# Second cross attention of a gated two-layer model: head pairs on alternating row and column tiles

**Profiler page.** The page is one execution under the profiler, slowest core; times in us unless marked ns, Lnnn a source line. Parts: engine busy times, 40 slices in busy tenths (PEclk is TensorE's granted clock), DMA queues, the critical chain, the costliest instruction groups (busy, mean ns, idle before and its releaser), DMA issues.

```text
span 3369.8 us, 37590 instructions
## 1 busy us (share of the span) xinstructions
PE 2895.5 (86%) x11940; PEld 1805.0 (54%) x11940; DVE 1542.0 (46%) x3299; ACT 1134.9 (34%) x2132; POOL 705.4 (21%) x551
## 2 busy tenths in 40 slices
PE   5466777777679999889999999998999999999885
PEld 2443433333334444368667876775566666666542
DVE  7849999999711011122223222221333444333566
ACT  1014433433321221024323442331444444444452
POOL 2414656556541112210000000000022200000002
PEclk9557888888789999969999999999999999999898
DMA  4000000010130000110000000001111000000001
GB/s 148 0 30 29 29 29 29 29 35 8 63 116 6 6 9 11 58 50 1 1 0 0 0 0 0 0 0 59 52 50 44 6 15 15 15 15 0 0 0 44
DMA packets 39648, 84.43 MB, mean 25 GB/s; under 512 B 3848, under 2 KB 14728, under 8 KB 38520
## 3 DMA queue, kind: packets, MB, share of 16 engines
q1 hardware_dynamic: 39544, 83.21, 7.3%
HBM read 79.53 MB, written 3.67 MB: 25 GB/s over the span
## 4 chain that ended last, share of the span: by engine, by line
PE 67%; issue 15%; DVE 13%; ACT 2%; POOL 1%; DVEq 1%; DMA 1%; SPq 0%; POOLq 0%; ACTq 0%
PE psum L1523 7%; PE psum L1636 7%; PE psum L1625 6%; PE psum L1510 6%; PE psum L1786 5%; PE psum L1718 5%; PE psum L1774 4%; PE psum L1739 4%; PE psum L1706 3%; PE psum L1564 3%; DVE arena L1890 3%; PE psum L1587 2%; PE psum L1687 2%; PE psum L1573 2%; PE psum L1612 2%
## 5 line engine op out<-in xcount | busy, mean ns | idle before, releaser
L2290 DVE CUSTOM_DVE_ANT_0 arena<-psum,arena 112x750 f32<-112x750 f32 x128 | 120.3, 940 | 423.2 <-PE psum L1786 422.0
L1113 ACT ACTIVATE arena<-psum 128x448 f32<-128x448 f32 (+3 forms) x176 | 74.6, 447 | 474.8 <-PE psum L1680 277.1
L1523 PE MATMUL psum<-arena 128*112 128x512 f32 x512 | 224.0, 598 | 0.7 <-ACT arena L1088 0.7
L1636 PE MATMUL psum<-arena 128*112 128x512 f32 x512 | 223.2, 594 | 0.6 <-ACT arena L1113 0.6
L949 ACT ACTIVATE arena<-psum 112x512 f32<-112x512 f32 (+4 forms) x192 | 101.1, 560 | 310.0 <-PE psum L1448 97.6
L1625 PE MATMUL psum<-arena 128*128 128x224 f32 x1024 | 203.2, 357 | 0.0
L1625 PEld LDWEIGHTS psum<-arena 128*128 128x128 f32 x1024 | 192.8, 191 | 8.5 <-issue 8.2
L1510 PE MATMUL psum<-arena 128*128 128x448 f32 x512 | 193.2, 539 | 0.8 <-ACT arena L1080 0.8
L2105 DVE TENSOR_TENSOR arena<-psum,X 112x512 f32<-112x512 f32 x16 | 11.1, 692 | 378.4 <-PE psum L1523 378.4
L1786 PE MATMUL psum<-arena 64*112 64x375 f32 x512 | 181.7, 497 | 0.6 <-ACT arena L1222 0.6
L860 POOL TENSOR_TENSOR arena<-mvt 112x2 f32<-112x2 f32 x8 | 1.6, 195 | 833.4 <-DVE mvt L2223 833.4
(11 more groups left out here) (261 smaller groups left out, 5426.8 us busy)
## 6 DMA issues: line engine op xcount, KB each, us to landing
arena<-in_ctxT SPq DMA_DIRECT2D x16, 1125.0 KB, 5.5
arena<-in_ctx SPq DMA_DIRECT2D x8, 1125.0 KB
arena<-in_L_xattn_W SPq DMA_DIRECT2D x1, 4096.0 KB, 12.4
arena<-in_L_ffn_up_wT SPq DMA_DIRECT2D x1, 4096.0 KB, 12.4
arena<-in_L_ffn_down_wT SPq DMA_DIRECT2D x1, 4096.0 KB, 13.2
X<-in_x SPq DMA_DIRECT2D x4, 896.0 KB, 9.4
arena<-in_L_xattn_W SPq DMA_DIRECT2D x1, 3584.0 KB, 12.5
arena<-in_x SPq DMA_DIRECT2D x16, 224.0 KB, 2.5
```

Source lines behind the costliest of these rows:

```text
L1523: mm = pe.matmul(psum[0:TP, 4 + t % 2, :], gT[:, k, t * TP:(t + 1) * TP], w2[:, k, :], start=k == 0, stop=k == KH - 1)
L1636: mm = pe.matmul(psum[0:TP, bank, :], gTb[:, k, t * TP:(t + 1) * TP], wd0[:, k, :], start=k == 0, stop=k == KH - 1)
L2290: V.tensor_tensor_reduce(Pc[:, u % 4, :].rearrange("p (g m) -> p g m", g=2), psum[0:TP, 2 * (u % 2):2 * (u % 2) + 2, 0:GH], maskc.rearrang ...
```

**Starting point.**

| What | Value |
| --- | --- |
| Runs | 3366.64, 3372.2 and 3372.97 us, median 3372.2 |
| Span of the profiled execution | 3369.8 us |
| TensorE busy, whole span | 2895.5 us (86%) |
| VectorE, ScalarE, GpSimd busy, whole span | 1542.0, 1134.9, 705.4 us |
| 2800 to 2900 us: TensorE, VectorE, ScalarE busy | 99.75, 38.42, 43.88 of 100 us |
| 2800 to 2900 us: granted TensorE clock | 1.00 |
| GpSimd, last step of one weight's rounding (128x5632), mean | 14.473 us |

**Task.**

```python
def _L1_xattn_ref(x, context, mask, W_q, W_k, W_v, W_o, b_o):
    q = (x @ W_q).reshape(b, n, HEADS, DIM_HEAD)         # b 8, n 224, HEADS 8, DIM_HEAD 64
    k = (context @ W_k).reshape(b, j, HEADS, DIM_HEAD)   # j 750
    v = (context @ W_v).reshape(b, j, HEADS, DIM_HEAD)
    sim = jnp.einsum('bihd,bjhd->bhij', q, k) * scale
    sim = jnp.where(mask[:, None, None, :], sim, max_neg)
    attn = jax.nn.softmax(sim, axis=-1)
    out = jnp.einsum('bhij,bjhd->bihd', attn, v).reshape(b, n, INNER)
    return out @ W_o + b_o

x = x + tanh(g_xattn[0]) * first_cross_attention(layernorm(x), ...)
x = x + tanh(g_ffn[0]) * first_block(layernorm(x), ...)           # self attention, experts
x = x + tanh(g_xattn[1]) * _L1_xattn_ref(layernorm(x), ctx, mask, ...)
x = x + tanh(g_ffn[1]) * second_ffn(layernorm(x), ...)            # gate, up and down, weights rounded to 8 bits
```

**Modification.** A unit pair is now two neighbouring heads of one half of the rows: its four score products alternate between the array's upper and lower 64 rows and fill all four score banks. Twelve transposes turn the pair through three banks, shared with the projections. A head pair's value product takes both halves at once (224 columns) and alternates between the two 64-column halves of the array. ScalarE's scaling of the 112x750 probabilities is gone: VectorE takes the reciprocals of the sums, spread over 64 columns a head, TensorE turns them, ScalarE copies them to memory, and VectorE multiplies the value product by them as it empties the bank. The output's gate and sum with X become one VectorE instruction, without ScalarE's copy. The weight buffer for rounding shrinks from 11 rows to 6, so that the three weights are loaded, measured and rounded in six parts, two in each of the first three batches.

```diff
 HS, DHS = 16, 32
 H1, DH1 = 8, 64
 U1 = TB * H1
+NPU = U1 // 2
+HP = H1 // 2
 IM = 1408
 KI = IM // 128
...
         rc = Region(arena, attn_at, attn_end)
         cxTc = rc(128, KV, G)
+        rc.end = ARENA
+        Rb = rc(128, S)
         mask_c8 = rc(TP, G, dt=U8)
-        rc.end = ARENA
+        maskc = rc(TP, G)
         kTc = rc(128, 4, G)
         vc = rc(GP, GC, D)
-        Pc = rc(TP, 4, G)
-        PTc = rc(GP, 2, GC, TP)
-        maskc = rc(TP, G)
+        Pc = [rc(TP, G) for _ in range(2)]
+        PTc = rc(GP, 2, 2 * GC, S)
...
@@ -412,6 +415,11 @@
         S4_DOUBLINGS = (((1, 1, 4), (2, 2, 5), (4, 4, 6), (8, 6, 7)), ((1, 1, 0), (2, 2, 1), (4, 4, 2), (8, 8, 3)))
 
         D_WEIGHTS = ((io["L1_ffn_w_gate"], KI), (io["L1_ffn_w_up"], KI), (io["L1_ffn_w_down"], KD))
+        D_PARTS = ((0, 0, 6), (0, 6, 5), (1, 0, 6), (1, 6, 5), (2, 0, 2), (2, 2, 2))
+
+        def part_rows(i):
+
+            return sum(n for _, _, n in D_PARTS[0:i])
 
 
         D_TURNS = [(w, k, a, n) for k in range(KD) for a, n in ((0, 8), (8, KI - 8)) for w in range(2)] + \
...
+        def turned_pair(n):
+            return [("p", (n, g)) for g in range(3)]
+
+        def c_units():
+            o = named(("v", 6))
+            for n in range(1, NPU):
+                o += turned_pair(n - 1) + [("r", (n - 3) // 2)] * (n >= 3 and n % 2)
+            return o
+        C_TAIL, C_LAST = turned_pair(NPU - 1), [("r", HP - 1)]
+        CA = Order((4, 5, 7), named(("xT", 2), ("k", 8), ("q", 2)) + c_units(),
+                   C_TAIL + named(("xT", 2)) + C_LAST + named(("k", 8), ("q", 2), ("o", 2)) + c_units(),
+                   C_TAIL + C_LAST + named(("o", 2)))
+        assert len(CA.first) % 3 == 0
+
+        def c_sem(it, name):
+            return c_emptied[CA.banks.index(CA.bank(it, name))]
+
+        def c_wait_emptied(eng, it, name):
+            eng.wait_ge(c_sem(it, name), CA.turn(it, name) + 1)
+
+        def step_of_unit(it, n):
+            return it + 1 if n == NPU - 1 else it
+
+        def step_of_pair(it, hp):
+            return it + 1 if hp == HP - 1 else it
 
...
             def d_raw(i):
 
-                w, rows = D_WEIGHTS[i]
+                w, a, n = D_PARTS[i]
                 if i:
                     sp.wait_ge(d_["w_quant"], i)
-                sp.dma_start(wraw.rearrange("p (a n) -> p a n", a=rows), rows_of(w)).then_inc(d_["l_wd"], 16)
+                src = rows_of(D_WEIGHTS[w][0])
+                sp.dma_start(wraw[:, 0:n * src.shape[2]].rearrange("p (a n) -> p a n", a=n), src[:, a:a + n, :]
+                             ).then_inc(d_["l_wd"], 16)
             d_raw(0)
 
...
-            def quantise(w):
-
-                rows = D_WEIGHTS[w][1]
-                width = KI * D // rows
-                done = Link(pool, d_["w_scale"], w * 2)
-                c = slice(KI * w, KI * w + rows)
-                pool.wait_ge(d_["w_max"], sum(r for _, r in D_WEIGHTS[0:w + 1]))
+            def quantise(i):
+
+                w, first_row, rows = D_PARTS[i]
+                width = KI * D // D_WEIGHTS[w][1]
+                done = Link(pool, d_["w_scale"], i * 2)
+                c = slice(KI * w + first_row, KI * w + first_row + rows)
+                pool.wait_ge(d_["w_max"], part_rows(i + 1))
                 done(pool.tensor_scalar(wsc[:, c], wsc[:, c], 1.0 / QMAX, None, ALU.mult))
                 done(pool.tensor_tensor(winv[:, c], wsc[:, c], minus_one[:, 0:rows], ALU.pow))
                 for a in range(rows):
                     v = wraw[:, a * width:(a + 1) * width]
-                    pool.tensor_scalar(v, v, winv[:, KI * w + a:KI * w + a + 1], MAGIC, ALU.mult, ALU.add
+                    k = KI * w + first_row + a
+                    pool.tensor_scalar(v, v, winv[:, k:k + 1], MAGIC, ALU.mult, ALU.add
                                        ).then_inc(d_["w_scaled"], 1)
-                pool.wait_ge(d_["w_scaled"], sum(r for _, r in D_WEIGHTS[0:w + 1]))
-                pool.tensor_scalar(wqs[w], wraw, MAGIC, None, ALU.subtract).then_inc(d_["w_quant"], 1)
-            c_step(0)
-            quantise(0)
-            c_step(1)
-            quantise(1)
-            c_step(2)
-            quantise(2)
+                pool.wait_ge(d_["w_scaled"], part_rows(i + 1))
+                pool.tensor_scalar(wqs[w][:, first_row * width:(first_row + rows) * width], wraw[:, 0:rows * width],
...
-            def c_scale(it, u):
-
-                act.wait_ge(c_["c_rden"], it * U1 + (u + 1))
-                act.activation(Pc[:, u % 4, :], Pc[:, u % 4, :], ACT.Copy, scale=rdenc[:, u:u + 1]
-                               ).then_inc(c_["c_scaled"], 1)
-
...
-            def c_out(it, t):
-
-                act.wait_ge(c_["cav_full"], it * U1 + (t + 1) * H1)
-                act.activation(oTc[:, :, t * TP:(t + 1) * TP],
-                               psum[:, 7, 0:KD * TP].rearrange("p (k m) -> p k m", k=KD), ACT.Copy
-                               ).then_inc(c_["cav_emptied"], 1)
+                               ).then_inc(c_sem(it, name), 1)
+
...
+            def c_weights(it, hp):
+
+                past(act, c_["c_norm"], it * HP + hp)
+                c_from(step_of_pair(it, hp), ("r", hp), Rb, lambda v: v[:, 0:S])
 
...
                     for g in range(2):
                         c_from(it, ("xT", g), xcT[:, 2 * g:2 * g + 2, :].rearrange("p a m -> p (a m)"),
                                lambda v: v[:, 0:2 * S])
+                if has_back(it):
+                    c_weights(it - 1, HP - 1)
+                if has_front(it):
                     for i in range(8):
                         c_from(it, ("k", i), kTc[:, i // 2, (i % 2) * GH:(i % 2 + 1) * GH], lambda v: v[:, 0:GH])
                     for g in range(2):
                         c_from(it, ("q", g), qTc[:, 2 * g:2 * g + 2, :].rearrange("p a m -> p (a m)"),
                                lambda v: v[:, 0:2 * S], scale=-DH1 ** -0.5)
-                if has_back(it):
-                    c_out(it - 1, 1)
-                    for t in range(TB):
-                        if t == 0 and not (isinstance(it, int) and it == 1):
-                            act.wait_ge(c_["cout"], (it - 1) * 14)
-                        c_from(it, ("o", t), oc[:, t, :], lambda v: v[0:TP, :], scale=gates[0:TP, 1:2])
-                if has_front(it):
                     if not first(it):
-                        act.wait_ge(c_["cav_full"], it * U1)
-                    for u in range(U1):
-                        if u == 2:
+                        act.wait_ge(c_["cav_full"], it * HP)
+                    for n in range(NPU):
+                        for a in range(2):
+                            u = 2 * n + a
+                            act.wait_ge(c_["cs_min"], it * U1 + (u + 1))
+                            act.activation(Pc[u % 4], Pc[u % 4], ACT.Exp, bias=nminc[:, u:u + 1], scale=-1.0,
+                                           accum_out=denc[:, u:u + 1]).then_inc(c_["exp_c"], 1)
+                        if n == 0:
                             for i in range(6):
                                 c_from(it, ("v", i), vc[:, i, :], lambda v: v[0:GP, :])
-                        if u >= 1:
-                            c_scale(it, u - 1)
-                        if u == H1 + 3:
-                            c_out(it, 0)
-                        act.wait_ge(c_["cs_min"], it * U1 + (u + 1))
-                        act.activation(Pc[:, u % 4, :], Pc[:, u % 4, :], ACT.Exp, bias=nminc[:, u:u + 1], scale=-1.0,
-                                       accum_out=denc[:, u:u + 1]).then_inc(c_["exp_c"], 1)
+                        if n >= 3 and n % 2:
+                            c_weights(it, (n - 3) // 2)
             steps_of(act, c_step)
             end_phase(act, 4)
 
...
             def ca_free(it, name):
-                past(pe, c_["ca_emptied"], CA.at(it, name) - 2)
+                past(pe, c_sem(it, name), CA.turn(it, name))
                 return CA.bank(it, name)
 
-            def c_turn_p(it, u):
-                pe.wait_ge(c_["c_scaled"], it * U1 + (u + 1))
+            def c_scores(it, n):
+
+                hp, t = divmod(n, TB)
+                if n == 0:
+                    for name in (("k", 7), ("q", 0), ("q", 1)):
+                        c_wait_emptied(pe, it, name)
+                past(pe, c_["cs_min"], it * U1 + 2 * n)
                 for g in range(2):
-                    past(pe, c_["ct_emptied"], it * 32 + (2 * u + g - 1))
-                    for i in range(3):
-                        c = 3 * g + i
-                        mm = pe.transpose(psum[0:GP, 5 + g, i * TP:(i + 1) * TP], Pc[:, u % 4, c * GP:(c + 1) * GP],
-                                          ident[0:TP, 0:TP])
-                    mm.then_inc(c_["ct_full"], 1)
-
-            def c_av(it, u):
-                t, h = divmod(u, H1)
-                if h == 0:
-                    past(pe, c_["cav_emptied"], it * TB + t)
```

(260 more changed lines are left out.)

10 lines of the change are left out of this document (1 added, 9 removed).

**Estimate beforehand.** TensorE was taken to bound the second cross attention. About 16 us saved per batch, 126 in eight, less 42 given back to weight quantisation, led to 3288 us, range 3245 to 3330.

**Effect.** The kernel now needs 2.6% less time.

The kernel took 3283.57 us in the median (3282.54 to 3288.06), against 3369.81 before (3366.64 to 3372.97): 86.2 us less, a ratio of 0.9743 with a 95% interval of 0.9729 to 0.9757. The profiled execution took 3284.17 us, its span is 3282.4 us.

What follows compares the result with a forecast made beforehand.

Steps and rivals of the forecast that it cites:

- the main cause: Second cross attention: strict alternation lets neighbouring matmuls use different array parts; four units' TensorE work falls from 14.36 to 9.0 us.
- the steady cost of four units: Second cross attention, a head pair over both halves: 9.8 us with waits for score banks and VectorE, against 14.36.
- what the weights give back: First three batches: row maxima crowd VectorE, second part's maxima wait for GpSimd and a load; 14 us each, 42 together.
- The other side: Second cross attention: value matmuls don't overlap, 80 us lost; with slower VectorE handovers 3385 us; chance of slower 0.04.

**Why the prediction was right, and where its terms were off.**

The forecast was 3288 us with a range of 3245 to 3330, and the kernel took 3283.6. The direction and the main cause were right. Three terms were off and largely cancelled, so that it is luck that the time came within 5 us.

**The main cause: two halves of the array at work at once.** In the second cross attention TensorE set the end almost without a gap (busy 99.75 of 100 us), so what its matmuls saved came off the time. Two details of the old trace were taken as a measure: eight score matmuls of two row halves that took 1.46 us, as long as four elsewhere, and two value products of different column halves that took 2.15 us instead of 2.62. With the change, a pair's scores took 1.45 us (forecast 1.46) and a head pair's value product 2.42 us (forecast about 2.4). With both heads scored from one row half the same eight matmuls took 2.71 us and the kernel 3338.2 us; with one head's value matmuls behind the other's the group took 3.98 us and the kernel 3327.2. What the Trainium skill, TensorEngine Tiling (Array Packing), Key Properties, says, that different tiles can load weights and multiply in parallel, these traces bear out for the multiplying (1.45 us against 2.71).

With both overlaps gone the kernel took 3386.4 us, 102.8 more than the change and slower than before by a ratio of 1.0037 (1.0022 to 1.0052). So without the overlaps there would have been no gain. The rest of the change still does something: without them four units at the full clock took 13.36 us, against 14.36 before and 10.47 with them. Of the 3.89 us won per four units, 2.89 are the overlaps' and 1.00 the rest's (pairs, wider streams, later division, which weren't tried apart). That the kernel without overlaps was nevertheless the slower one came with stretches at the lower clock in its later batches (15 us in its profile) and with the weights in its first three (another 15).

**Mis-sized: the steady cost of four units.** It was put at 9.8 us, 9.0 of TensorE's work and 0.8 of waits. Measured were 10.47: from start to start of the groups the work was 8.74, but the waits 1.73. VectorE's total was about right (8.5 us forecast; 8.6 measured, 10.47 less its idle 1.85). But by the forecast's own rows the minima and copies fill 7.8 of the 8.5, which left 0.7 for the reciprocals and the division together; the reciprocals are one instruction of 1.75 us that stands between the minima and the copies of the same pair, so that TensorE's second transposes wait 1.01 us for the copies. With four reciprocals and a spreading copy instead, that wait vanished and four units cost 9.29 us, less than forecast. A later batch saved 100.6 - 85.8 = 14.8 us, where 16 were forecast; in eight batches 118 us, where 126 were reckoned (eight times 16 would be 128).

**Mis-sized: what the weights give back.** 42 us were forecast for the first three batches, on the ground that row maxima crowd VectorE and that the second part must wait for GpSimd and a load. Both happen, but they cost 9.6, 9.8 and 7.4 us a batch, 27 together; without the maxima the kernel took 26.2 us less. With maxima that wait for nothing it took 11.5 us less, so the wait is somewhat less than half. A part of this cost that the forecast didn't name is a lowered clock: the granted clock was 0.93 to 0.95 in those stretches, and after TensorE had waited 5.57 us the scores took 2.84 us instead of 1.52, at 1.2 instead of 2.4 GHz; without the maxima the clock was 1.00. By an estimate from the starts of the groups in the timeline, the ones at the lower clock took about 4.5 us longer in each of the three batches than the same groups elsewhere, half of the cost.

**Overlooked: the end of the last batch.** The forecast put nothing for it. From the last value product to the next block's first transposes 17.8 us pass, against 14.8 before. These are the chains that ended last (start us, us, what), before and after:

```profile
3161.64 2.14 PE psum L1718 x24
3163.77 3.63 PE psum L1766 x8
3167.49 0.70 ACT arena L1222
3168.21 0.70 DVE arena L2268
...
3178.53 4.23 PE psum L1824 x38
```

```profile
3071.54 2.49 PE psum L1761 x24
3074.03 0.36 PE psum L1771 x2
3074.47 0.37 ACT arena L1263
3074.93 0.40 DVE arena L2323
3075.38 7.13 PE psum L1811 x16
3082.54 0.75 DVE X L2331
...
3091.85 4.22 PE psum L1862 x38
```

In both kernels the output's sixteen matmuls stand behind the last value product. Before, they began at once, and after the first eight ScalarE and VectorE went on with the first half of the rows while TensorE made the second. Now the last division with its turned reciprocals comes first, 1.35 us, and VectorE adds both halves to X before it begins the bias and the sums of the first, so that the chain waits for all sixteen matmuls, 3.45 us more. What follows them is 1.73 us shorter than before.

The sum is then 8 x 14.8 - 27 - 3 = 88 us, close to the 86.2 measured. The forecast sum was 126 - 42 = 84: too much for the steady part and nothing for the end, against too much for the weights.

**The other side.** The strongest way to a slower kernel was value matmuls that do not overlap, 4.9 us a pair and 80 us in all. That overlap did come. Even in the one-after-the-other order the group took only 3.98 us and cost the kernel 43.6 us, so this condition alone would not have made it slower; losing the row overlap as well does.

**What to carry to other kernels.**

Where matmuls use half the array's rows or half its columns, look in the trace for a place where two of different halves happen to be neighbours: its start-to-start time tells what alternation is worth before anything is rewritten. Then keep them adjacent, and where many matmuls of one half would follow each other, alternate one by one: 24 value matmuls took 2.42 us alternating and 3.98 in two runs of twelve. For the scores the order made no such difference: four of one row half and then four of the other took 1.46 us in the old kernel, and the alternating eight 1.45. When the first engine gets faster, size each instruction of the second from a row of its own shape, and look at where it stands in the queue, not only at the sum.

**What the runs showed of the hardware.**

- VectorE's reciprocal is slow by element: 112x256 took 1.75 us, 112x4 took 0.17, and a copy of 112x256 took 0.29. Spreading before the reciprocal costs 1.28 us more than spreading after it (1.747 - 0.171 - 0.294).
- That copy from memory to memory seems to be held by GpSimd. In the kernel with four reciprocals, four of the 32 copies took 5.31, 6.59, 7.77 and 6.56 us; each ended 0.14 to 0.16 us after GpSimd's rounding instruction that was running when it began. Three more took 0.95 to 0.98 us. The reciprocals from memory in the measured change were not held: all 32 took 1.74 to 1.75 us, also the one that began at 2428.16, within a rounding of 7.98 us from 2426.33. The Trainium skill, SBUF — State Buffer, section "SBUF: two separate sides", says that VectorE in a two-port mode and GpSimd take a shared port pair as an exclusive lock for a whole instruction; the four copies agree with it.
- The granted clock fell without a long pause, too. With both heads scored from one row half, in the stretch of 2800 to 2900 us the clock was 0.97 and twelve transposes took 2.83 us instead of 1.56, at the lower level (1.2 GHz), although TensorE had had no wait above 0.56 us since 2803.8. With both overlaps gone it fell, after waits of at most 0.9 us, in three of the four batches timed after the weights. What brought it down there wasn't tried.
